# First taps made in another order, the first convolution tile written out by parts, and a share moved ahead of the first down product

## Chip, cores and metric

The kernel runs on one Trainium2 chip, on 8 cores at once. Every core runs the same program on its own slice of the tokens, with no exchange between them. The time of an execution is the device time in microseconds of the slowest of the 8 cores. All times below are microseconds (us) unless marked ns.

## What is computed

One hybrid layer over 4 sequences of 512 tokens with 128 channels, in fp32:

```python
x = x + attn_a(layernorm(x))     # rms norm, W_in, causal convolution with 4 taps, silu, chunked scan, gate, W_out
x = x + ffn(layernorm(x))        # router softmax, top 2 of 8 experts, clipped gated unit, weighted sum
x = x + attn_b(layernorm(x))     # 16 heads, normalised q and k, softmax over the 4 sequences, out_w
x = x + ffn(layernorm(x))
```

The part that the change touches most is the beginning of attn_a: `h = rms(layernorm(x))`, then for each of 256 inner channels a causal convolution over time of `h @ W_x.T` with 4 taps. The kernel folds the taps into the weights: `W_x` times tap k is one matrix `WxT[k]`, and a tile of 128 tokens is the sum over the 4 taps of (tokens shifted by the tap) @ `WxT[k]`. Each such product is made of three fp32r products of rounded parts, HI x HI, HI x LO and LO x HI, so a tile of 256 channels takes 12 products of 256 columns.

## The kernel before, in words

The program of each engine is written out by hand, in order, with semaphores between engines (`pe.wait_ge(name, n)` holds the engine's queue until the count is reached). `pe` is TensorE (PE), `act` ScalarE (ACT), `dve` VectorE (DVE), `pool` GpSimd (POOL), `sp` the DMA queue of SyncE. The transfers lie on SP's queue (x in four groups of four tiles, `wx`, then the larger weights) and on ACT's (taps, `cols`, two small ones).

The beginning goes as follows. PE spreads the tap row over the partitions with two products (L1221, halves 0 and 1), waits for `cols` and makes the small weights `Wm` (L1227). Then come 7 products that are thrown away, `keep_busy(7, ident, ident)` (L1214, L1230), 128 columns each, then `turn(0)` and `turn(1)`, which transpose the first two groups of normalised tokens (L1128, four transposes each), small products (L1235, L1238), 4 more products that are thrown away (L1241), and the convolution (L1133): `conv_tile(0, 0)`, `conv_tile(0, 1)` and so on, with the step-size products (L1165) between the taps of some tiles.

DVE takes the statistics of x (L731 to L743), makes the taps' weights in two halves (L790, `wtap_made`), normalises group 1 (L748), and makes the LO parts: `trailing_taps(half)` for the weights (L805, `wtap_lo`), `trailing_halves(own)` for group 0 (L799, `h0_lo`) and `trailing(1, ...)` for group 1 (L754, `first_rows` and `hT_ready`). ACT scales group 0 (L512), rounds the taps' weights (`rounded_taps`, L516 to L522, `wtap_hi`), rounds group 0 (L525) and group 1 (`rounded(1)`, L532, `hT_hi`), and after `h0_lo` reaches 2 copies `hown` (L538), writes the shifted copies of group 0 (L543), rounds `wB` (L550), copies four masks (L564 to L567) and takes the step sizes through `softplus(HALVES)` (L556 to L560).

From there DVE makes the rates `laR` (L830, L831), POOL multiplies them out into `A2` in four operations (L419, `A2_ready`), and PE takes `A2` in two pairs of products, the differences, one pair for each half g (L1262): the first waits for two of the four operations, the second for all of them. PE's convolution tiles 0 to 5 stand in its queue ahead of the first difference, everything else behind.

`experts(f)` runs twice, in the middle and at the end. There `gate_pair`, `up_pair` and `share` (L1437, spreads the weights of two experts over the partitions) feed ACT and DVE, and `down(q)` (L1445) sums the experts; DVE's `gate_shares(q)` (L1007) waits for `share(q)`.

Of the kernel before, what the change touches and what calls it, by code (L numbers as in the profile page):

```python
# [44 lines left out]
HI, LO = 0, 1  # L45
# [32 lines left out]
def hybrid_layer(nc, x_win, cols_d, taps_d, rows_d, bias_d, wx_d, wdt_d, wzbc_d, wo_d, att_d, gu_d, dn_d, db_d, out):  # L78
    with ExitStack() as ctx:
# [195 lines left out]
        def tokens(a, i, tap):  # L275

            if i < 4:
                return hP[:, a, tap, i * P:(i + 1) * P]
            j, b = divmod(i - 4, NB)
            return hT[:, a, b, CH + j * P + tap:CH + j * P + tap + P]  # L280
# [8 lines left out]
        def conv_bank(n):  # L289
            return pX[n % 3]  # L290
# [197 lines left out]
        def _(act):  # L488
# [25 lines left out]

            scaled(0, 0)
            def rounded_taps(half):  # L516
                act.wait_ge(wtap_made, half + 1)
                k = slice(half * TAPS // 2, (half + 1) * TAPS // 2)
                copy(WxT[:, HI, k, :], wtap[:, k, :], wtap_hi)

            rounded_taps(0)
            rounded_taps(1)  # L522
            act.wait_ge(hT_psum, 1)
            act.wait_ge(col_in, 16)
# [2 lines left out]
            def rounded(g):  # L527
                act.wait_ge(hT_psum, g + 1)
                at = PAD + CH + (g - 1) * P
                copy(hT[:, HI, :, at:at + P], pT[g % 2][:, :].rearrange("p (b l) -> p b l", b=NB), hT_hi, col("gin"))  # L530

            rounded(1)  # L532
            act.wait_ge(wc_psum, 1)
            act.activation(Wc[:, HI, :], pS[:, H:2 * H], ACT.Copy)
            copy(bm[:, :], pS[:, 2 * H:3 * H], wc_hi)
# [181 lines left out]
        def _(dve):  # L717
# [66 lines left out]
            stats(0)  # L784
            stats(1)
            dve.wait_ge(wx_in, 16)
            for half in range(2):
                k = slice(half * TAPS // 2, (half + 1) * TAPS // 2)
                dve.wait_ge(taps_psum, half + 1)
                dve.tensor_tensor(wtap[:, k, :], wx[:, :].unsqueeze(1).to_broadcast([P, TAPS // 2, DI]),  # L790
                                  pX[half][:, :].rearrange("p (t c) -> p t c", t=TAPS // 2),
                                  ALU.mult).then_inc(wtap_made, 1)
# [7 lines left out]
                                         ALU.mult, ALU.subtract).then_inc(h0_lo, 1)  # L800

            def trailing_taps(half):
                dve.wait_ge(wtap_hi, half + 1)
                k = slice(half * TAPS // 2, (half + 1) * TAPS // 2)
                dve.tensor_tensor(WxT[:, LO, k, :], wtap[:, k, :], WxT[:, HI, k, :].bitcast(F32),  # L805
                                  ALU.subtract).then_inc(wtap_lo, 1)

            trailing_taps(0)
            trailing_halves(0)
            trailing(1, slice(0, 2), first_rows)  # L810
            trailing_taps(1)
            trailing_halves(1)
            dve.wait_ge(wc_hi, 1)
            dve.tensor_tensor(Wc[:, LO, :], pS[:, H:2 * H], Wc[:, HI, :].bitcast(F32), ALU.subtract).then_inc(wc_made, 1)
# [311 lines left out]
        def _(pe):  # L1126
# [43 lines left out]
            def conv_tile(n, c, group=None):  # L1170

                i = PAIRS[n][c]
                dst = conv_bank(n)[:, c * DI:(c + 1) * DI] if n < LAST else last_bank[c][:, 0:DI]
                for tap in range(TAPS):
                    if n == 0 and c == 0 and tap % (TAPS // 2) == 0:
                        pe.wait_ge(wtap_lo, tap // (TAPS // 2) + 1)
                    ins = product(dst, lambda a: tokens(a, i, tap), lambda a: WxT[:, a, tap, :], start=tap == 0,
                                  stop=n != LAST and tap == TAPS - 1)
                    if group is not None and tap < TAPS - 1:
                        step_size(4 * group + tap)  # L1180
                if group is not None:
                    step_size(4 * group + TAPS - 1)
                if n == LAST:
                    pe.wait_ge(brow_made, 1)
                    ins = bias_rows(dst, "conv")
                if c or n == LAST:
                    ins.then_inc(x_psum, 1)
# [23 lines left out]
            def keep_busy(n, weights, rows, where=pZ[0]):  # L1211

                for _ in range(n):
                    pe.matmul(where[:, 0:rows.shape[1]], weights, rows, start=True, stop=True)  # L1214


            pe.wait_ge(const_made, 1)
            pe.wait_ge(taps_in, 16)
            for half in range(2):
                c = slice(half * TAPS * DI // 2, (half + 1) * TAPS * DI // 2)  # L1220
                pe.matmul(pX[half][:, :], ones_r[0:1, :].bitcast(F32), taps_row[:, c], start=True,  # L1221
                          stop=True).then_inc(taps_psum, 1)
# [4 lines left out]
                ins = pe.matmul(pS[0:H, k * n:(k + 1) * n], wdt[:, k, :], headmean[:, :], start=True, stop=True)  # L1227
            ins.then_inc(wm_psum, 1)
            pe.wait_ge(ident_made, 1)
            keep_busy(7, ident[:, :], ident[:, :])  # L1230
            turn(0)
            turn(1)
            pe.wait_ge(dt_in, 16)
# [4 lines left out]
                ins = pe.matmul(pS[:, 2 * H + k * n:2 * H + (k + 1) * n], cols[:, at:at + 1].to_broadcast([P, P]),  # L1238
                                headmean[:, :], start=True, stop=True)
            ins.then_inc(wc_psum, 1)  # L1240
            keep_busy(4, ident[:, :], ident[:, :])  # L1241
            pe.wait_ge(wtap_made, 2)
            pe.wait_ge(first_rows, 1)
            pe.wait_ge(halo_ready, 1)
            conv_tile(0, 0)
            conv_tile(0, 1, group=0)
            pe.wait_ge(hT_ready, 1)
            conv_tile(1, 0)
# [151 lines left out]
            def experts(f):  # L1400
# [67 lines left out]
                pe.wait_ge(gub_made, 3)  # L1468
                for t in range(NOWN):
                    pe.matmul([pZ[1], pS][t][:, 0:DM], wT[:, t * P:(t + 1) * P], down_bias[:, :], start=True, stop=False)  # L1470
                pe.wait_ge(dn_in, 16)
                down(0)
                share(3)
                for q in range(1, NQ):
                    down(q)

# [122 lines left out]
```

## Time and profile before

| | |
|---|---|
| median of 3 executions | 118.14 us (116.83 to 118.86) |
| profiled execution, its own time | 116.24 us |
| its span, first to last instruction, slowest core (core 5) | 114.5 us |
| spans of the 8 cores | 112.3 to 114.5 us |
| busy on core 5 | PE 105.8, DVE 72.0, ACT 55.1, POOL 34.4 us |

The profiled execution is one execution, and its time is the span of its slowest core with 1.74 us around it. It is quicker than the three of the median. Busy time is a sum over the span and doesn't say who waits for whom; that is read from the chain of waits and the timeline of single cores.

### The profile page before, as it was taken

How to read it: one execution, taken by the hardware profiler on the slowest of the kernel's cores; microseconds unless marked ns; L12 is line 12 of the kernel's file. 1: busy time of each engine (PE TensorE's matmuls, PEld its weight loads, DVE VectorE, ACT ScalarE, POOL GpSimd, SP SyncE). 2: the span in 40 equal slices, each digit the busy share in tenths (PEclk: the TensorE clock that was granted, in tenths of full speed). 3: DMA queues.
4: the chain of work that ended last, by engine and by line, in shares of the span. 5: the costliest groups of instructions: out<-in, count | busy, mean ns of one | idle time of the engine just before them, and what ended most of it. 6: DMA issues, size and time to landing. Idle time of an engine off the chain costs nothing.

```text
span 114.5 us, 2361 instructions; the slowest of 8 cores (112.3 to 114.5 us)
## 1 busy us (share of the span) xinstructions
PE 105.8 (92%) x892; PEld 96.6 (84%) x892; DVE 72.0 (63%) x220; ACT 55.1 (48%) x127; POOL 34.4 (30%) x68
## 2 busy tenths in 40 slices
PE   0949999999999999999999899999999969999991
PEld 0319899999999998999888698899989968888991
DVE  0369599679381954904655964698626684666962
ACT  0309469952458952027325353998025011159900
POOL 6983145599508050003300150014140000300320
PEclk9999999999999999999999999999999999999999
DMA  2859996000000000000000000000000000000001
GB/s 60 92 110 315 315 287 230 0 0 3 3 0 6 0 0 0 6 0 0 0 6 0 0 0 6 0 0 0 3 0 6 0 0 0 0 0 6 0 0 46
DMA packets 2255, 4.29 MB, mean 37 GB/s; under 512 B 538, under 2 KB 1218, under 8 KB 2116
## 3 DMA queue, kind: packets, MB, share of 16 engines
q1 hardware_dynamic: 1936, 4.04, 12.8%
q8 instruction: 7, 0.11, 0.4%
q10 hardware_dynamic: 308, 0.10, 0.4%
q14 instruction: 4, 0.03, 0.1%
HBM read 4.01 MB, written 0.13 MB: 36 GB/s over the span
## 4 chain that ended last, share of the span: by engine, by line
PE 82%; DVE 7%; DMA 6%; issue 1%; ACT 1%; ACTq 0%; DVEq 0%
PE convA L1133 10%; PE stateEven L1214 10%; PE convB L1133 9%; DMA cols<-in_cols 6%; PE convC L1133 5%; PE stateEven L1206 4%; PE stateOdd L1445 3%; PE small L1445 3%; PE turnA L1133 3%; PE turnB L1133 2%; PE stateOdd L1206 2%; PE convC L1344 2%; PE stateOdd L1133 2%; PE small L1165 2%; PE convB L1527 1%; PE small L1128 1%
## 5 line engine op out<-in xcount | busy, mean ns | idle before, releaser
L356 POOL TENSOR_TENSOR lr<-lv,minus_half 128x1 f32<-128x1 f32 (+1 forms) x10 | 7.6, 756 | 20.6 <-DVE lv L948 16.6
L1133 PE MATMUL convA<-WxT,hT 128*128 128x256 f32 x84 | 12.6, 292 | 0.0
L1214 PE MATMUL stateEven<-WxT 128*128 128x256 f32 x70 | 11.2, 297 | 0.0
L1133 PEld LDWEIGHTS convA<-WxT,hT 128*128 128x128 f32 x84 | 10.9, 189 | 0.2
L1214 PEld LDWEIGHTS stateEven<-WxT 128*128 128x128 f32 x70 | 9.3, 193 | 0.2
L474 POOL TENSOR_SCALAR xc<-xc 128x512 f32<-128x512 f32 x4 | 3.3, 815 | 18.4 <-ACT xc L668 18.4
L731 DVE BATCH_NORM_STATS2 bst<-x 128x6 f32<-128x128 f32 x16 | 3.5, 281 | 5.6 <-DMA x<-in_x 5.6
L593 ACT ACTIVATE xc<-xc 128x512 f32<-128x512 f32 x7 | 4.2, 626 | 5.5 <-DVE xc L781 5.5
L868 DVE TENSOR_TENSOR xs<-xc,dec 128x512 f32<-128x512 f32 x6 | 4.0, 689 | 4.1 <-ACT xc L593 4.1
L1019 DVE TENSOR_TENSOR xc<-xc,xs 128x512 f32<-128x512 f32 (+1 forms) x10 | 5.7, 584 | 0.3
L1133 PE MATMUL convB<-WxT,hT 128*128 128x256 f32 x36 | 5.4, 293 | 0.0
L1206 PE MATMUL stateEven<-xs,h 128*128 128x256 f32 (+1 forms) x16 | 5.0, 404 | 0.0
L1445 PE MATMUL stateOdd<-wdn,xc 128*128 128x128 f32 x32 | 5.0, 278 | 0.0
L419 POOL TENSOR_TENSOR A<-laR,tri 128x512 fp32r<-128x512 f32 x4 | 4.5, 1160 | 1.2 <-DVE laR L831 1.2
L1445 PE MATMUL small<-wdn,xc 128*128 128x128 f32 x32 | 4.9, 275 | 0.0
L1206 PE MATMUL stateOdd<-xs,h 128*128 128x256 f32 (+1 forms) x16 | 4.7, 385 | 0.0
L1221 PE MATMUL convA<-xs,ones_r 1*128 1x512 f32 x2 | 2.1, 1136 | 2.7 <-POOL headmean L351 2.7
L1133 PEld LDWEIGHTS convB<-WxT,hT 128*128 128x128 f32 x36 | 4.6, 189 | 0.0
L1214 PE MATMUL stateEven<-ident 128*128 128x128 f32 x22 | 4.5, 379 | 0.0
L454 POOL TENSOR_TENSOR e<-sz,dec 128x512 f32<-128x512 f32 x1 | 1.1, 1137 | 10.7 <-ACT sz L648 10.7
L1445 PEld LDWEIGHTS stateOdd<-wdn,xc 128*128 128x128 f32 x32 | 4.2, 192 | 0.0
L1445 PEld LDWEIGHTS small<-wdn,xc 128*128 128x128 f32 x32 | 4.2, 192 | 0.0
(326 smaller groups left out, 293.7 us busy)
## 6 DMA issues: line engine op xcount, KB each, us to landing
x<-in_x SPq DMA_DIRECT2D x4, 256.0 KB, 7.3
gu_raw<-in_gu SPq DMA_DIRECT2D x1, 1024.0 KB, 12.0
wzbc<-in_wzbc SPq DMA_DIRECT2D x1, 640.0 KB, 9.9
wdn<-in_dn SPq DMA_DIRECT2D x1, 512.0 KB, 12.3
attw<-in_att SPq DMA_DIRECT2D x1, 256.0 KB, 10.4
wx<-in_wx SPq DMA_DIRECT2D x1, 128.0 KB, 6.7
conv_bias<-in_bias SPq DMA_DIRECT2D x1, 128.0 KB, 7.9
WoT<-in_wo SPq DMA_DIRECT2D x1, 128.0 KB, 11.8
```

What stands on the lines that cost most here:

```text
L356: pool.tensor_tensor(dst, src, minus_half[:, 0:n], ALU.pow).then_inc(done[1], 1)
L419: pool.tensor_tensor(A2[:, a, g, :, :, :], parity(laR[:, a, :].bitcast(F32), g).unsqueeze(3).to_broadcast([P, NOWN, NPAIR, CH]), tri[:, :] ...
L474: pool.tensor_scalar(up[:, e, :], up[:, e, :], GLU_LIMIT + 1.0, 1.0 - GLU_LIMIT, ALU.min, ALU.max).then_inc(clip_ready, 1)
L593: act.activation(x_pair, x_pair, ACT.Silu).then_inc(xc_ready, 1)
L731: ins = dve.bn_stats(bst[:, i, :], x[:, i, :])
L868: dve.tensor_tensor(by_head(xs[:, a:z + 1, :]), by_head(xc[:, a:z + 1, :]), per_head(dec[:, a * H:(z + 1) * H], 2), ALU.mult).then_inc(xs_ ...
L1019: dve.tensor_tensor(av[:, e, c], up[:, e, c], gl[:, e, c], ALU.mult).then_inc(av_ready, 1)
L1133: ins = pe.matmul(dst, left(a), right(b), start=start and n == 0, stop=stop and n == 2, skip_group_check=shared_bank)
L1165: ins = pe.matmul(pS[:, P + 2 * H * i:P + 2 * H * (i + 1)], tokens(a, i, PAD), Wc[:, :, :].rearrange("p a h -> p (a h)"), start=a == HI, s ...
L1206: ins = pe.matmul(sum_bank(b), h[at:at + k, i, :], xs[at:at + k, i, :], start=n == 0, stop=i >= NT - NB, skip_group_check=True)
L1214: pe.matmul(where[:, 0:rows.shape[1]], weights, rows, start=True, stop=True)
L1445: ins = pe.matmul([pZ[1], pS][t][:, 0:DM], av[:, e, t * P:(t + 1) * P], wdn[:, e, :], start=False, stop=e == E - 1)
```

## The change

PE spreads half 1 of the tap row first, DVE makes half 1 (taps 2 and 3) before half 0 (taps 0 and 1), and the LO part of half 1 first too. On ACT the rounding of half 0 moves from before the rounding of token group 0 to behind the rounding of group 1. The first convolution tile (n = 0, c = 0) becomes `first_tile()`, the same 12 products in another order, each part behind the wait for what it reads. Of the products that are thrown away, 7 of 128 columns ahead of `turn(0)` become 2 of 256 columns, which read x and so wait for its first transfer, and the 4 ahead of the convolution go. In `experts`, `share(3)` stands ahead of `down(0)` and of the wait for its weights, no longer behind.

```diff
@@ -514,11 +514,10 @@
 
             scaled(0, 0)
             def rounded_taps(half):
-                act.wait_ge(wtap_made, half + 1)
+                act.wait_ge(wtap_made, 2 - half)
                 k = slice(half * TAPS // 2, (half + 1) * TAPS // 2)
                 copy(WxT[:, HI, k, :], wtap[:, k, :], wtap_hi)
 
-            rounded_taps(0)
             rounded_taps(1)
             act.wait_ge(hT_psum, 1)
             act.wait_ge(col_in, 16)
@@ -530,6 +529,7 @@
                 copy(hT[:, HI, :, at:at + P], pT[g % 2][:, :].rearrange("p (b l) -> p b l", b=NB), hT_hi, col("gin"))
 
             rounded(1)
+            rounded_taps(0)
             act.wait_ge(wc_psum, 1)
             act.activation(Wc[:, HI, :], pS[:, H:2 * H], ACT.Copy)
             copy(bm[:, :], pS[:, 2 * H:3 * H], wc_hi)
@@ -784,9 +784,9 @@
             stats(0)
             stats(1)
             dve.wait_ge(wx_in, 16)
-            for half in range(2):
+            for half in (1, 0):
                 k = slice(half * TAPS // 2, (half + 1) * TAPS // 2)
-                dve.wait_ge(taps_psum, half + 1)
+                dve.wait_ge(taps_psum, 2 - half)
                 dve.tensor_tensor(wtap[:, k, :], wx[:, :].unsqueeze(1).to_broadcast([P, TAPS // 2, DI]),
                                   pX[half][:, :].rearrange("p (t c) -> p t c", t=TAPS // 2),
                                   ALU.mult).then_inc(wtap_made, 1)
@@ -800,15 +800,15 @@
                                          ALU.mult, ALU.subtract).then_inc(h0_lo, 1)
 
             def trailing_taps(half):
-                dve.wait_ge(wtap_hi, half + 1)
+                dve.wait_ge(wtap_hi, 2 - half)
                 k = slice(half * TAPS // 2, (half + 1) * TAPS // 2)
                 dve.tensor_tensor(WxT[:, LO, k, :], wtap[:, k, :], WxT[:, HI, k, :].bitcast(F32),
                                   ALU.subtract).then_inc(wtap_lo, 1)
 
-            trailing_taps(0)
+            trailing_taps(1)
             trailing_halves(0)
             trailing(1, slice(0, 2), first_rows)
-            trailing_taps(1)
+            trailing_taps(0)
             trailing_halves(1)
             dve.wait_ge(wc_hi, 1)
             dve.tensor_tensor(Wc[:, LO, :], pS[:, H:2 * H], Wc[:, HI, :].bitcast(F32), ALU.subtract).then_inc(wc_made, 1)
@@ -1172,8 +1172,6 @@
                 i = PAIRS[n][c]
                 dst = conv_bank(n)[:, c * DI:(c + 1) * DI] if n < LAST else last_bank[c][:, 0:DI]
                 for tap in range(TAPS):
-                    if n == 0 and c == 0 and tap % (TAPS // 2) == 0:
-                        pe.wait_ge(wtap_lo, tap // (TAPS // 2) + 1)
                     ins = product(dst, lambda a: tokens(a, i, tap), lambda a: WxT[:, a, tap, :], start=tap == 0,
                                   stop=n != LAST and tap == TAPS - 1)
                     if group is not None and tap < TAPS - 1:
@@ -1214,9 +1212,36 @@
                     pe.matmul(where[:, 0:rows.shape[1]], weights, rows, start=True, stop=True)
 
 
+            def first_tile():
+
+                i, dst = PAIRS[0][0], conv_bank(0)[:, 0:DI]
+
+                def part(tap, a, b):
+                    pe.matmul(dst, tokens(a, i, tap), WxT[:, b, tap, :], start=tap == PAD and a == b,
+                              stop=tap == 0 and a == LO)
+
+                pe.wait_ge(wtap_made, 2)
+                pe.wait_ge(hT_hi, 1)
+                pe.wait_ge(wtap_lo, 1)
+                part(3, HI, HI)
+                part(3, HI, LO)
+                pe.wait_ge(halo_ready, 1)
+                part(2, HI, HI)
+                part(2, HI, LO)
+                pe.wait_ge(first_rows, 1)
+                part(3, LO, HI)
+                part(2, LO, HI)
+                pe.wait_ge(wtap_hi, 2)
+                part(1, HI, HI)
+                part(0, HI, HI)
+                pe.wait_ge(wtap_lo, 2)
+                for tap in (1, 0):
+                    part(tap, HI, LO)
+                    part(tap, LO, HI)
+
             pe.wait_ge(const_made, 1)
             pe.wait_ge(taps_in, 16)
-            for half in range(2):
+            for half in (1, 0):
                 c = slice(half * TAPS * DI // 2, (half + 1) * TAPS * DI // 2)
                 pe.matmul(pX[half][:, :], ones_r[0:1, :].bitcast(F32), taps_row[:, c], start=True,
                           stop=True).then_inc(taps_psum, 1)
@@ -1227,7 +1252,8 @@
                 ins = pe.matmul(pS[0:H, k * n:(k + 1) * n], wdt[:, k, :], headmean[:, :], start=True, stop=True)
             ins.then_inc(wm_psum, 1)
             pe.wait_ge(ident_made, 1)
-            keep_busy(7, ident[:, :], ident[:, :])
+            pe.wait_ge(x_in[0], 16)
+            keep_busy(2, ident[:, :], x[:, 0:2, :].rearrange("p t c -> p (t c)"))
             turn(0)
             turn(1)
             pe.wait_ge(dt_in, 16)
@@ -1238,11 +1264,7 @@
                 ins = pe.matmul(pS[:, 2 * H + k * n:2 * H + (k + 1) * n], cols[:, at:at + 1].to_broadcast([P, P]),
                                 headmean[:, :], start=True, stop=True)
             ins.then_inc(wc_psum, 1)
-            keep_busy(4, ident[:, :], ident[:, :])
-            pe.wait_ge(wtap_made, 2)
-            pe.wait_ge(first_rows, 1)
-            pe.wait_ge(halo_ready, 1)
-            conv_tile(0, 0)
+            first_tile()
             conv_tile(0, 1, group=0)
             pe.wait_ge(hT_ready, 1)
             conv_tile(1, 0)
@@ -1468,9 +1490,9 @@
                 pe.wait_ge(gub_made, 3)
                 for t in range(NOWN):
                     pe.matmul([pZ[1], pS][t][:, 0:DM], wT[:, t * P:(t + 1) * P], down_bias[:, :], start=True, stop=False)
+                share(3)
                 pe.wait_ge(dn_in, 16)
                 down(0)
-                share(3)
                 for q in range(1, NQ):
                     down(q)
```

## Rows read from the trace of the kernel before

**Rows 1.** Cores: microseconds from first to last instruction, mean granted TensorE clock.

```profile
core 0: 113.5 us, clock 1.000
...
core 5: 114.5 us, clock 1.000
...
core 7: 112.3 us, clock 0.999
```

**Rows 2.** Chain of waits, core 5, its first 17 us: start us, us, what.

```profile
8.32 3.29 PE stateEven L1214 x14
11.61 0.85 PE turnA L1128 x4
...
13.31 0.52 PE small L1235 x2
13.83 0.58 PE small L1238 x4
14.41 1.00 PE stateEven L1214 x8
15.41 1.79 PE convA L1133 x15
```

**Rows 3.** Timeline, A2 and the second difference, core 5, then core 0.

```profile
22.92 4.52 POOL L419 TENSOR_TENSOR A<-laR,tri 128x512 fp32r<-128x512 f32 x4 [1.25 <-DVE laR L831]
27.57 0.42 PEld L1262 LDWEIGHTS turnB<-A,after_half_r 128*128 128x128 f32 x2
...
22.14 4.52 POOL L419 TENSOR_TENSOR A<-laR,tri 128x512 fp32r<-128x512 f32 x4 [1.03 <-DVE laR L831]
26.78 0.30 PEld L1262 LDWEIGHTS turnB<-A,after_half_r 128*128 128x128 f32 x2 [0.31 <-issue]
```

**Rows 4.** Timeline, from hown to laR, core 5, then hown of core 0.

```profile
15.70 0.47 ACT L495 ACTIVATE hown<-turnA,cols 128x256 f32<-128x256 f32 x1 [1.00 <-DVE wgu L799]
20.92 0.23 ACT L556 ACTIVATE dt<-dt 128x32 f32<-128x32 f32 x1
22.67 0.18 DVE L831 TENSOR_TENSOR laR<-logA,laR 128x16 fp32r<-128x16 f32 x1
...
14.93 0.47 ACT L495 ACTIVATE hown<-turnA,cols 128x256 f32<-128x256 f32 x1 [1.28 <-DVE wgu L799]
```

**Rows 5.** Timeline, core 5, what the transposes wait for and feed.

```profile
4.76 0.87 DVE L731 BATCH_NORM_STATS2 bst<-x 128x6 f32<-128x128 f32 x4 [4.76 <-DMA x<-in_x]
8.75 1.63 ACT L512 ACTIVATE h<-x,nm,lr 128x128 f32<-128x128 f32 x4
10.29 1.13 ACT L495 ACTIVATE WxT<-xs 128x512 fp32r<-128x512 f32 x2
10.47 1.11 DVE L748 TENSOR_SCALAR h<-x,mv,lr 128x128 f32<-128x128 f32 x4
13.35 0.69 ACT L495 ACTIVATE hT<-turnB,cols 128x512 fp32r<-128x512 f32 x1 [0.17 <-PE turnB L1128]
14.47 0.79 DVE L805 TENSOR_TENSOR WxT<-xs,WxT 128x512 fp32r<-128x512 f32 x1
```

**Rows 6.** Timeline, core 1, where the first transposes wait for ACT.

```profile
10.73 1.12 PE L1128 MATMUL turnA<-ident,h 128*128 128x128 f32 x4 [0.24 <-ACT h L512]
11.89 0.69 ACT L495 ACTIVATE wgu<-turnA,cols 128x512 fp32r<-128x512 f32 x1 [0.16 <-PE turnA L1128]
12.62 0.69 ACT L495 ACTIVATE hT<-turnB,cols 128x512 fp32r<-128x512 f32 x1
```

**Rows 7.** Chain of waits, core 0, its second four transposes.

```profile
12.07 0.44 PE turnB L1128 x4
```

**Rows 8.** Windows, core 5: busy PE, PEld, DVE, ACT, POOL (instructions), granted clock, DMA, GB/s.

```profile
9.00:10.00 1.00, 1.00 (x7) 1.00 (x6) 0.97 (x5) 1.00 (x4) 0.59 (x1) 1.00 0.91 329
```

**Rows 9.** Timeline, core 5, first experts: the first down, and gate_shares(3).

```profile
77.48 0.66 PE L1445 MATMUL stateOdd<-wdn,xc 128*128 128x128 f32 x4
78.94 0.69 DVE L1007 SCALAR_TENSOR_TENSOR xs<-xs,stateEven 128x512 f32<-128x512 f32 x1 [0.29 <-PE stateEven L1437]
```

## Prediction

> **What bounds the kernel now.** I read four views in this order. First the spans of the cores [rows 1]: they lie 2.2 us apart, 112.3 to 114.5, and the time is that of the last, core 5, so a change helps only as far as it helps the slowest core. Second, the chain of waits of core 5 [rows 2]: from 8.32 on it is PE without a break: 7 thrown-away products (14 records, 3.29 us), transposes, small products, 4 more thrown-away products (1.00), then the first tile at 15.41. By that view alone, whatever PE saves before 15.41 comes off the end.
>
> The third view speaks against this. The second difference needs all four A2 operations of POOL. On core 5 they end at 22.92 + 4.52 = 27.44 and PE's weight load for that difference starts at 27.57; on core 0 they end at 26.66 and the load starts at 26.78, after PE's loads stood idle for 0.31 [rows 3]. The distance is 0.12 to 0.13 on both. And from the end of A2 to the end of the span it is 113.5 - 26.66 = 86.8 on core 0 and 114.5 - 27.44 = 87.1 on core 5 [rows 1, 3]. So PE and POOL arrive together, POOL a little later, and **the end follows A2**. The chain of waits hides that, because PE's stall there is only a tenth or three.
>
> Fourth, what sets A2 [rows 4]: A2 waits for laR (22.67), laR for ACT's softplus (20.92), and ACT stands in an unbroken queue since hown (15.70), which waited 1.00 us for DVE's second `trailing_halves`. From hown to the end of A2 it is 11.74 on core 5 and 26.66 - 14.93 = 11.73 on core 0. Hence the question is not when PE begins the first tile, but **when hown starts**.
>
> **The change part by part, on core 5.** *Fillers ahead of turn(0).* 7 x 128 = 896 columns become 2 x 256 = 512. At the same speed that is 3.29 x 512 / 896 = 1.88 us, so they end at 10.2 and not at 11.61 [rows 2]. But turn(0) needs ACT's scaled tokens, which end at 8.75 + 1.63 = 10.38 [rows 5]. So turn(0) starts at about 10.43 and 1.2 us are saved at this point, not 1.41. The new wait for x holds all of PE's queue, the transposes first, but the statistics read x at 4.76 [rows 5], 3.5 us before the fillers: nothing. If x came last, ACT's scaling would be later still.
>
> *The transposes.* On core 1 the first transposes wait for ACT already: start 10.73, ACT takes them at 11.89, 1.16 later [rows 6]. With that distance group 0 is rounded from 11.59. turn(1) needs the normalised group 1, 10.47 + 1.11 = 11.58 [rows 5], so it starts at 11.63 and ACT rounds group 1 from 12.79, against 13.35. So of the 1.2 us, 0.56 are left here: DVE's normalisation is next late.
>
> *The new order on ACT and DVE.* Half 0 is now rounded behind group 1: 12.79 + 0.69 + 0.57 (half of the 1.13 for two) = 14.05 [rows 5]. Then DVE makes its LO part and after it `trailing_halves(1)`; from the start of that LO part to hown it was 15.70 - 14.47 = 1.23 [rows 4, 5]. So hown starts at 14.05 + 1.23 = 15.28, against 15.70: **0.42 earlier**. The move itself costs about 0.15 of the 0.56, as in the old order the rounding of half 0 was done long before. Bounds: 0.56 if ACT and DVE overlap these steps, 0.3 if DVE takes the second one as slowly as its slowest. The exchange of halves in PE's tap products and on DVE costs nothing, since both halves are spread before DVE asks for either and the sum of DVE's work is the same.
>
> *First tile by parts, no fillers ahead.* The same 12 products. The last four wait for the LO part of half 0, at about 14.05 + 0.8 = 14.85, and the tile then ends at 14.85 + 4 x 0.12 = 15.3 if PE is at its upper speed (1.79 us for 15 products [rows 2]). Before, 12 products from 15.41 ended at 16.85. So PE would gain 1.5 us, of which only 0.42 can be used: the second difference now waits some 1.1 us for POOL. At the lower speed (0.24 each) the tile starts behind the small products, 12.75 + 0.52 + 0.58 = 13.85 (the transposes end 0.04 before ACT takes them, as 13.31 and 13.35 show), and ends at 16.75, 0.1 before its old end. Its gain is then 0.1, and PE is the bound again. The waits inside the tile hold PE's later tiles, which share the same A2 limit. Removing the fillers' 1.00 us therefore has a value between 0 and 1.5 on PE and at most 0.42 at the end.
>
> *Clock.* The granted clock reads 1.00 in all stretches [rows 8], so the level is read from durations: a filler record takes 235 ns in the first group and 125 ns in the second, transposes 212 ns each on core 5 and 110 ns in core 0's second four [rows 2, 7], the two levels of 1.2 and 2.4 GHz. On core 5 the rise falls between 13.83 and 14.41, after 3.29 us of fillers, 1.7 of transposes and 1.1 of small products. After the change fewer fillers and two short gaps stand there. I take the first tile as between the two speeds, which leaves 0.1 to 0.42. The Trainium skill, TensorE: Matmul & The Clock Gate, Part 4: PE-mode transpose, says that the full clock "doesn't engage for transpose-mode". Core 0's second four transposes at 110 ns [rows 7] disagree as far as running at the upper level goes; whether transposes help to bring it about, no row here shows. By that page the first tile would run at the lower level on more cores, which is the second rival below.
>
> *share(3) in front.* The same two products (0.24 us) before instead of behind eight others. PE has no idle time in front of the first down (77.48), and the only one who waits for this share is DVE, 0.29 us [rows 9], which is not on the chain. PE's sum of work stays: 0, between -0.1 and +0.1 for both passes. No DMA is moved, and nothing passes another entry in the queues of SP or POOL; POOL's halo copy comes earlier with DVE's first `trailing_halves`.
>
> Sum on the profiled execution: 116.24 (114.5 span and 1.74 around it) - 0.4 = 115.8. The other cores hardly move: core 1 had no filler to lose [rows 6] and pays the 0.15, core 0 (113.5) at worst the same, both below core 5's new 114.1. The three unprofiled runs have a median of 118.14, 1.9 above the profiled one; the same difference gives **117.7**.
>
> **The rivals.** *More is saved (0.2).* In slower runs the slowest core may be one whose `cols` came later still. Then fillers, not ACT or DVE, start both turns, and the whole 1.41 arrives at hown, less the 0.15: 118.14 - 1.26 = 116.9. For it: fillers bound core 5 but not core 1 [rows 2, 6]. Against: x can be the late transfer just as well.
>
> *The clock rises late (0.2), the case that ends slower.* With c the time of the rise, PE loses (c - 13.85) / 2 from the small products' end on, and has 1.56 us in hand (13.85 against 15.41). It is slower on core 5 from c = 17.0 on; with c = 18.0 it loses 2.1 - 1.56 = 0.5: 118.6. For it: less work ahead of the transposes, and core 5 was still at the lower level at 13.3 even with all fillers [rows 2]. Against: from 13.85 the queue holds dense products alone.
>
> *It doesn't do what it says (0.15).* Where x is late, as on core 1, the transposes start no earlier, and only the later rounding of half 0 is left, 0.15 on hown: 118.3.
>
> **How the numbers follow.** Forecast 117.7 with 0.45. Its own bounds (0.1 to 0.56) give 117.6 to 118.0, the rivals 116.9 to 118.6. The three runs of before lie 2.0 apart, so a median of three may be 0.6 off either way: 116.2 to 119.0 as the range. About 2% (2.4 us) is what a measurement of this kernel can tell from no change; no case reaches it, only scatter with the first or the second rival: faster 0.06, within 0.88, slower 0.06.
>
> **What would show it.** Transposes of the slow cores start right behind ACT's scaling; rounding of group 1 near 12.8; hown about 0.4 earlier on a core with late `cols`, unchanged or later on the others; from hown to the end of A2 still 11.7; PE idle in front of the second difference, by up to a microsecond; from the end of A2 to the end of the span still 86.8 to 87.1. The prediction is wrong if the distance from A2 to the end changes, if PE reaches the difference after A2 because its products take 240 ns until 17 us or later, or if gaps appear around the first down.

## Result and profile after

The change made the kernel slower: 119.85 us median of 4 (119.2 to 121.23) against 118.16 of 4 for the kernel before, ratio 1.0256 with a 95% interval of 1.0201 to 1.0311. The forecast was 117.7 with 116.2 to 119.0. By the medians alone the loss is 1.69 us, or 1.4%. Here and below a ratio leaves out executions set aside as disturbed, among them those over 1.5% above the fastest of their kernel, while a median counts all, so the two can differ by about a per cent.

The spans of the cores of the kernel after answer to [rows 1]; columns as there.

```profile
core 0: 116.4 us, clock 1.000
core 1: 113.9 us, clock 1.000
core 2: 118.0 us, clock 1.000
core 3: 118.3 us, clock 1.000
core 4: 113.4 us, clock 1.000
core 5: 117.2 us, clock 1.000
core 6: 114.0 us, clock 1.000
core 7: 118.7 us, clock 0.971
```

The first thing to see is the split. Cores 1, 4 and 6 take 113.4 to 114.0, as all took before (112.3 to 114.5); the others take 2.4 to 4.7 more than core 6. They run the same program, so the cause is not the amount of work. The chain of waits of core 3, one of the slow ones, answers to [rows 2].

```profile
11.35 1.11 PE turnA L1128 x4
12.46 1.06 PE turnB L1128 x4
13.53 0.52 PE small L1261 x2
14.05 0.94 PE small L1264 x4
14.99 2.77 PE convA L1220 x12
17.76 0.64 PE convA L1133 x3
18.40 0.23 PE small L1165 x2
18.62 0.84 PE convA L1133 x3
```

The first tile's 12 products take 2.77, 231 ns each, and the tiles behind it 0.84 for 3: the lower of the two levels (1.2 and 2.4 GHz). Before, 15 products took 1.79 [rows 2]. When the level rises on this core is read from the windows: us, then busy PE, PEld, DVE, ACT, POOL with the number of instructions that run in the window, granted clock, DMA share, GB/s.

```profile
14.00:16.00 2.00, 2.00 (x10) 2.00 (x10) 1.69 (x5) 1.09 (x5) 1.85 (x6) 1.00 1.00 333
16.00:18.00 2.00, 2.00 (x12) 2.00 (x11) 1.90 (x10) 2.00 (x5) 0.01 (x1) 1.00 1.00 273
...
22.00:24.00 2.00, 2.00 (x11) 2.00 (x11) 1.89 (x11) 1.62 (x6) 0.00 (x0) 1.00 0.00 0
24.00:26.00 2.00, 2.00 (x19) 2.00 (x18) 0.92 (x3) 0.61 (x2) 1.57 (x2) 1.00 0.03 8
```

PE is busy for 2.00 of every 2.00 us, but only 10 to 12 of its instructions run in a window until 24, and 19 behind it. The same window of core 5 before the change:

```profile
16.00:18.00 2.00, 2.00 (x20) 2.00 (x19) 1.87 (x11) 2.00 (x5) 0.00 (x0) 1.00 0.84 284
```

So the level rose at about 24 on core 3, behind 9 us of products without a gap. Core 4 is the only one on which it rose where the prediction supposed, by the start of the first tile. Its timeline answers to [rows 3, 4, 6], that of core 3 stands in the second fence: start, us, engine, line, what, and in brackets the idle time ahead of it with its cause.

```profile
10.44 1.11 PE L1128 MATMUL turnA<-ident,h 128*128 128x128 f32 x4 [0.37 <-ACT h L512]
12.43 0.69 ACT L495 ACTIVATE hT<-turnB,cols 128x512 fp32r<-128x512 f32 x1 [0.15 <-PE turnB L1128]
13.22 1.94 PE L1220 MATMUL convA<-WxT,hT 128*128 128x256 f32 x12
14.79 0.48 ACT L495 ACTIVATE hown<-turnA,cols 128x256 f32<-128x256 f32 x1 [1.02 <-DVE wgu L799]
22.01 4.52 POOL L419 TENSOR_TENSOR A<-laR,tri 128x512 fp32r<-128x512 f32 x4 [1.24 <-DVE laR L831]
26.65 0.30 PEld L1284 LDWEIGHTS turnB<-A,after_half_r 128*128 128x128 f32 x2 [0.66 <-issue]
```

```profile
9.00 2.07 PE L1212 MATMUL stateEven<-x,ident 128*128 128x256 f32 x4
11.35 1.11 PE L1128 MATMUL turnA<-ident,h 128*128 128x128 f32 x4 [0.27 <-ACT h L512]
13.56 0.69 ACT L495 ACTIVATE hT<-turnB,cols 128x512 fp32r<-128x512 f32 x1 [0.37 <-PE turnB L1128]
15.92 0.47 ACT L495 ACTIVATE hown<-turnA,cols 128x256 f32<-128x256 f32 x1 [0.65 <-DVE wgu L799]
24.43 4.07 POOL L419 TENSOR_TENSOR A<-laR,tri 128x512 fp32r<-128x512 f32 x4 [2.64 <-DVE laR L831]
31.43 0.42 PEld L1284 LDWEIGHTS turnB<-A,after_half_r 128*128 128x128 f32 x2
```

On core 4 everything goes as forecast: hown to the end of A2 is 14.79 to 26.53, 11.74; the second difference starts 0.12 behind, PE having been idle for 0.66; 113.4 - 26.65 = 86.75 are left. On core 3 A2 ends at 28.50 and PE reaches the difference at 31.43, 2.93 later and without idle time: **PE is the bound again**. A2 itself is late too, since the convolution feeds the step sizes (hown to its end is 12.58). From the difference on it is 118.3 - 31.43 = 86.87, as on core 4 and as before, 114.5 - 27.57 = 86.93 on core 5 [rows 1, 3]. But for core 7, the whole loss is made before the second difference. By core, after the change, with c the time of the rise as the windows' counts and the products' durations show it:

| core | first tile starts | c, about | second difference | first tile to difference | rest of span |
|---|---|---|---|---|---|
| 4 | 13.22 | 12.3 | 26.65 | 13.43 | 86.75 |
| 1 | 13.30 | 16.2 | 27.01 | 13.71 | 86.89 |
| 6 | 13.47 | 16.4 | 27.11 | 13.64 | 86.89 |
| 0 | 14.64 | 20.3 | 29.55 | 14.91 | 86.85 |
| 7 | 15.12 | 20.3 | 29.79 | 14.67 | 88.91 |
| 5 | 13.78 | 22 to 23 | 30.31 | 16.53 | 86.89 |
| 2 | 14.43 | 24 | 31.03 | 16.60 | 86.97 |
| 3 | 14.85 | 24 | 31.43 | 16.58 | 86.87 |

The price follows c. Core 4's own PE work takes 13.43 - 0.66 = 12.77; core 3 takes 3.81 more, where (24 - 14.85) / 2 = 4.6 less some 0.4 of waits inside core 4's first tile would give 4.2. Core 7's rest is longer for another reason, told at the end.

### The profile page after: what moved, and what is told of

Its sections match the earlier page's. It is cut to its first block, busy times and chain, and to the rows that moved or that the text cites. A ratio compares the mean times of both kernels' runs of the same rounds, so it can differ in the third digit from the quotient of the medians.

```text
span 118.7 us, 2325 instructions; the slowest of 8 cores (113.4 to 118.7 us)
## 1 busy us (share of the span) xinstructions
PE 109.3 (92%) x874; PEld 99.3 (84%) x874; DVE 70.8 (60%) x220; ACT 55.1 (46%) x127; POOL 33.8 (29%) x68
## 4 chain that ended last, share of the span: by engine, by line
PE 82%; DMA 6%; DVE 5%; ACT 2%; ACTq 1%; issue 1%; DVEq 0%
PE convA L1133 10%; PE stateEven L1212 9%; PE convB L1133 9%; DMA bias<-in_bias 6%; PE convC L1133 5%; PE stateEven L1204 4%; PE small L1467 3%; PE stateOdd L1467 3%; PE turnA L1133 3%; PE turnB L1133 2%; PE convA L1220 2%; PE stateOdd L1204 2%; PE convB L1549 2%; PE small L1165 2%; PE convC L1366 2%; PE stateOdd L1133 2%
## 5 line engine op out<-in xcount | busy, mean ns | idle before, releaser
L1212 PE MATMUL stateEven<-WxT 128*128 128x256 f32 x70 | 13.0, 331 | 0.0
L1133 PE MATMUL convA<-WxT,hT 128*128 128x256 f32 x72 | 12.0, 307 | 0.0
L1212 PEld LDWEIGHTS stateEven<-WxT 128*128 128x128 f32 x70 | 10.9, 225 | 0.2
L1133 PEld LDWEIGHTS convA<-WxT,hT 128*128 128x128 f32 x72 | 10.3, 204 | 0.2
L1246 PE MATMUL convB<-xs,ones_r 1*128 1x512 f32 x2 | 2.1, 1136 | 2.7 <-POOL headmean L351 2.7
L445 POOL TENSOR_TENSOR M<-M,tri 128x512 f32<-128x512 f32 x2 | 2.5, 1290 | 5.5 <-DVE xc L781 5.5
## 6 DMA issues: line engine op xcount, KB each, us to landing
gu_raw<-in_gu SPq DMA_DIRECT2D x1, 1024.0 KB, 11.7
```

What stands on the lines that cost most here:

```text
L445: pool.tensor_tensor(M[:, g, :, :], M[:, g, :, :], tri[:, :].unsqueeze(1).to_broadcast([P, NOWN * NPAIR, CH]), ALU.mult).then_inc(M_ready, 1)
L1133: ins = pe.matmul(dst, left(a), right(b), start=start and n == 0, stop=stop and n == 2, skip_group_check=shared_bank)
```

## Experiments

In the expectations, theory 1 is that the thinner fillers let TensorE's level rise late; theory 2 puts the loss into the new order, a third into the moved share, and rival 1b into the wait for x or the other operand. Theory A, in the later ones, is that the end follows A2, theory B that PE alone bounds the beginning. The first four runs answer by halves of the change.

**Fillers alone**, in the kernel before:

```diff
-            keep_busy(7, ident[:, :], ident[:, :])
+            pe.wait_ge(x_in[0], 16)
+            keep_busy(2, ident[:, :], x[:, 0:2, :].rearrange("p t c -> p (t c)"))
...
-            keep_busy(4, ident[:, :], ident[:, :])
```

> The kernel before with the change of the thrown-away products alone: 2 of 256 columns that wait for x for the 7 of 128 ahead of the first transposes, and none for the 4 ahead of the convolution. Theory 1 (TensorE stays at its lower level, because less work stands ahead of the convolution): as slow as the changed kernel, a ratio of 1.015 to 1.035, with convolution products of about 230 ns on several cores until 16 to 24 us. Theory 2 (the new order of rounding and of the parts of the first tile makes PE wait): no loss here, 0.99 to 1.00, since the order is the old one.

Measured 118.72 against 116.45, ratio 1.0279 (1.0216 to 1.0343): as large a loss as the whole change, within the two intervals. From 16 to 18 us 12 to 14 PE instructions run on five of the eight cores and 19 on three.

**The rest alone**: the kernel after with both groups of fillers as they were.

```diff
-            pe.wait_ge(x_in[0], 16)
-            keep_busy(2, ident[:, :], x[:, 0:2, :].rearrange("p t c -> p (t c)"))
+            keep_busy(7, ident[:, :], ident[:, :])
...
+            keep_busy(4, ident[:, :], ident[:, :])
             first_tile()
```

> The changed kernel with both groups of thrown-away products as before (7 and 4 of 128 columns); the new order of the taps, the first tile by parts and the moved share stay. Theory 1: back to the time of before, 0.995 to 1.005, convolution products of 120 ns from the first tile on; hown some 0.15 us later against the rounding of group 1 than before, so perhaps +0.1 us. Theory 2: slow, 1.015 or more.

Measured 116.84, ratio 1.0039 (1.0003 to 1.0075). The order of taps, the first tile by parts and the share bring nothing, and cost next to nothing.

**Only the 7 back**, not the 4:

```diff
-            pe.wait_ge(x_in[0], 16)
-            keep_busy(2, ident[:, :], x[:, 0:2, :].rearrange("p t c -> p (t c)"))
+            keep_busy(7, ident[:, :], ident[:, :])
```

> The changed kernel with the 7 products of 128 columns ahead of the first transposes back, but without the 4 ahead of the convolution. Theory 1: the level rises before or within the first tile on most cores, and PE reaches the second difference up to 1 us earlier and waits there for A2: 0.99 to 1.005. If the 4 were needed too for the rise, 1.01 to 1.03. Theory 2: 1.015 or more.

Measured 116.43, ratio 1.0033 (1.0006 to 1.006). This kernel differs from the one after by this edit alone, so **the first group of fillers is the cause** (its amount, its operand or its wait for x, which the next runs take apart), and the second group, 1.00 us of PE's time [rows 2], can go for nothing lost and nothing won.

**The share alone**, in the kernel before:

```diff
+                share(3)
                 pe.wait_ge(dn_in, 16)
                 down(0)
-                share(3)
```

> The kernel before with share(3) ahead of the first down product alone. Every theory of the beginning: no change, 0.997 to 1.003, since PE has no idle time there and DVE's gate_shares(3) is not waited for. A third theory, that the moved share takes part in the loss (a gap around the first down in either pass), expects 1.005 or more.

Measured 116.64, ratio 1.0054 (1.002 to 1.0087). The half per cent doesn't come from the share: from the second difference to the end it is 86.72 to 86.92 on its cores and 86.72 to 86.93 on those before, and this stretch holds both places of the share. The wait of 0.29 that [rows 9] show is gone; here core 6 of this kernel, no bracket behind the last line:

```profile
77.86 0.45 PE L1437 MATMUL stateEven<-wT,sel_r 128*128 128x256 f32 x2
78.15 0.61 PE L1445 MATMUL stateOdd<-wdn,xc 128*128 128x128 f32 x4
78.95 0.68 DVE L1007 SCALAR_TENSOR_TENSOR xs<-xs,stateEven 128x512 f32<-128x512 f32 x1
```

What the half per cent is then, the profile shows only as the spread of the beginning between cores: on core 6 the first tile starts at 15.08 and the level rises only at about 16. The medians, 116.64 and 116.45, lie 0.2% apart.

**How much, which and where.** Next came the amount of filler work, its operand and its place. A third product of 256 columns in the kernel after:

```diff
-            keep_busy(2, ident[:, :], x[:, 0:2, :].rearrange("p t c -> p (t c)"))
+            keep_busy(3, ident[:, :], x[:, 0:2, :].rearrange("p t c -> p (t c)"))
```

> The changed kernel with 3 thrown-away products of 256 columns for 2, one size changed. Theory 1 (the rise of the level hangs on the work ahead of the transposes): fewer cores at the lower level in the convolution, between the changed kernel and the one with 7 products, a ratio to before of 1.002 to 1.015. Rival 1b (it is the wait for x or the other operand that matters, not the amount): no better than the changed kernel, 1.02 or more.

Measured 117.7 against 117.77, ratio 1.0037 (0.9973 to 1.0102). One product, 0.85 us of PE's time (the fillers take 2.93 for 2.08), gives the loss back as far as the interval can tell, with two cores of eight still at 12 from 16 to 18.

The 4 fillers back in front of the first tile, the 2 kept:

```diff
+            keep_busy(4, ident[:, :], ident[:, :])
             first_tile()
```

> The changed kernel with the 4 products of 128 columns ahead of the first tile back, and the 2 of 256 columns ahead of the transposes as changed. Theory 1: the 4 stand behind the transposes and small products, where PE had dense convolution products anyway; on a core that is at the lower level they take 0.94 us and raise it hardly sooner, so it stays slow, 1.015 to 1.03. If the 4 were what raised the level before: 1.00 to 1.01.

Measured 118.89, ratio 1.0219 (1.0168 to 1.0271). As much filler work as with the third product and more, but behind the transposes: no help. They run at the lower level themselves, 1.9 to 2 us where [rows 2] had 1.00 (the 0.94 expected was too little), and the first tile comes at 15 to 16.

The same 512 columns as four products that don't read x:

```diff
-            pe.wait_ge(x_in[0], 16)
-            keep_busy(2, ident[:, :], x[:, 0:2, :].rearrange("p t c -> p (t c)"))
+            keep_busy(4, ident[:, :], ident[:, :])
```

> The changed kernel with 4 thrown-away products of 128 columns on the identity, without the wait for x, for the 2 of 256 columns on x: the same 512 columns. Theory 1 (the amount of work ahead counts): as slow as the changed kernel, 1.015 to 1.03. Rival 1b (the wait for x, or x as operand, counts): 1.00 to 1.01.

Measured 119.63 against 118.06, ratio 1.0159 (1.0075 to 1.0243). Neither the wait for x nor the operand makes the loss: without both it stays, though the interval alone still touches the rival's 1.01, and with both it goes as soon as a third product is there. What is left is the amount ahead of the transposes. It is not the gap behind the fillers either: on core 0 of the kernel after PE goes from them to the transposes without one over 0.15 us and the level rises at 20.3, on core 4 there is one of 0.37 and it rises at 12.3.

The 7 fillers earlier, ahead of the wait for `cols`, in the kernel before, with two copies of ACT (`Wm`, `brow`) behind the taps' roundings so that nothing of ACT's waits for them:

```diff
+            pe.wait_ge(ident_made, 1)
+            keep_busy(7, ident[:, :], ident[:, :])
             pe.wait_ge(col_in, 16)
...
-            pe.wait_ge(ident_made, 1)
-            keep_busy(7, ident[:, :], ident[:, :])
```

> The kernel before with its 7 thrown-away products moved ahead of the wait for cols, into time in which PE has nothing to do, and with ACT's two copies that wait for cols and bias moved behind the rounding of the taps, so that they don't hold ACT's scaling of group 0. Theory 1 with theory A: the level rises about when the transposes start, these start right behind the scaling on every core, hown starts 0.4 to 1 us earlier on the slow cores, and the end follows: 0.985 to 0.995, span from the second difference on 86.8. If the rise came later, because PE then has nothing to do between the 7 products and the transposes: 1.00 to 1.02. If the end didn't follow A2 and hown: 1.00.

Measured 118.58 against 118.06, ratio 1.0107 (1.0039 to 1.0175): under 2%, and no gain where 0.985 to 0.995 was expected, though the fillers are the same. The same edit in the kernel after (7 ahead of `cols` in place of 2 behind it):

> The changed kernel with 7 products of 128 columns ahead of the wait for cols instead of its 2, and the same two copies of ACT moved behind the rounding of the taps. Theory 1 with theory A: faster than before by as much as hown moves, 0.985 to 0.995, and much the same as the kernel before with the same move, since PE's lead in the first tile only waits for A2; the missing 4 products cost nothing unless the level has not risen by the first tile (then 1.00 to 1.02).

Measured 119.21, ratio 1.0142 (1.0075 to 1.0208). Core 0 of this kernel shows one reason, in the timeline and in the windows:

```profile
6.43 3.36 PE L1212 MATMUL stateEven<-ident 128*128 128x128 f32 x14
10.08 0.66 PE L1128 MATMUL turnA<-ident,h 128*128 128x128 f32 x4
12.40 0.66 PE L1128 MATMUL turnB<-ident,h 128*128 128x128 f32 x4 [1.66 <-DVE h L748]
14.12 2.91 PE L1220 MATMUL convA<-WxT,hT 128*128 128x256 f32 x12
```

```profile
12.00:14.00 2.00, 1.60 (x10) 1.42 (x10) 1.52 (x5) 1.22 (x3) 0.52 (x3) 0.85 1.06 403
14.00:16.00 2.00, 2.00 (x11) 2.00 (x11) 1.94 (x6) 1.09 (x5) 1.47 (x5) 0.50 0.93 315
...
22.00:24.00 2.00, 2.00 (x13) 2.00 (x12) 1.89 (x10) 1.84 (x6) 0.31 (x1) 0.59 0.00 0
24.00:26.00 2.00, 2.00 (x20) 2.00 (x19) 0.21 (x1) 0.00 (x0) 2.00 (x3) 1.00 0.04 8
```

The level had risen: four transposes in 0.66 at 10.08, against 1.11 on core 3 above. Then PE waited 1.66 us for DVE's normalised group 1, the level fell (0.85, then 0.50 granted), and the convolution ran at 230 to 240 ns a product until past 23. So the place of the fillers counts beside their amount: **here the gap between them and the convolution took back what they had brought**. Behind the wait for `cols` they ended right at the transposes. The gap is not the only reason: on core 3 of the same run PE is busy without one from 6 us on, and the level still rises only between 22 and 24.

**ACT's softplus ahead of the four mask copies** tests the other half of the prediction, that the end follows A2. In the kernel before:

```diff
+            softplus(HALVES, own_z, own_ln)
             act.wait_ge(const_made, 2)
...
-            softplus(HALVES, own_z, own_ln)
```

> The kernel before with ACT's first softplus ahead of the four mask copies instead of behind them, nothing else. Theory A (the end follows the end of A2, PE arrives only 0.1 to 0.35 us before it): A2 ends about 0.8 us earlier against hown (10.9 for 11.7 us), PE's stall at the second difference goes, and the time falls by 0.1 to 0.3 us, 0.997 to 0.999. Theory B (PE alone bounds the beginning, A2 only happens to end near it): 1.000, and no stall was there to lose. Were A2 the bound with much PE time in hand, it would be 0.993.

Measured 117.5, ratio 1.0011 (0.9946 to 1.0077). Core 0 of it, beside [rows 3]:

```profile
14.67 0.48 ACT L495 ACTIVATE hown<-turnA,cols 128x256 f32<-128x256 f32 x1 [1.28 <-DVE wgu L799]
19.09 0.23 ACT L556 ACTIVATE dt<-dt 128x32 f32<-128x32 f32 x1 [0.28 <-DVE dt L766]
21.24 4.52 POOL L419 TENSOR_TENSOR A<-laR,tri 128x512 fp32r<-128x512 f32 x4 [0.34 <-DVE laR L831]
26.29 0.42 PEld L1262 LDWEIGHTS turnB<-A,after_half_r 128*128 128x128 f32 x2
```

A2 ends at 25.76, 11.09 behind hown and not 11.73, and PE arrives at 26.29 without idle time. The stall of 0.1 to 0.35 is gone and no more, as PE was only that far ahead. Cores 3 and 4 of this profile took 116.3 and 116.6: with all the fillers of before, their level rose late as well (11 instructions from 16 to 18, in the table below).

**Joined.** The kernel after with the 7 fillers back and the softplus early:

> The changed kernel with the 7 products of 128 columns back, none ahead of the convolution, and the early softplus. Theory A: PE is 0.5 to 1 us ahead at the second difference there, so an A2 that ends 0.8 us earlier is worth most of that: span from the second difference on still 86.8, and 0.4 to 0.9 % less than the kernel with 7 products alone, 0.993 to 0.999 against before. Theory B: as that kernel, 1.003.

Measured 119.92 (117.39 to 126.28), ratio 1.0143 (0.9924 to 1.0361): inconclusive. The kernel after with the fillers ahead of `cols` and the softplus early:

> The same as the last with ACT's first softplus ahead of the four mask copies. Theory A: PE's lead of 0.5 to 1 us at the second difference is freed, as A2 ends 0.8 us earlier against hown: 0.3 to 0.8 % less than without it, 0.978 to 0.992. If PE has no lead there, no difference.

Measured 119.44 against 118.06, ratio 1.0025 (0.9943 to 1.0107): the 0.978 to 0.992 expected didn't come. In its profile 11 to 13 PE instructions run from 16 to 18 on six of the eight cores.

The last three take the two ACT copies by themselves. In the kernel before:

```diff
-            act.wait_ge(wm_psum, 1)
-            copy(Wm[:, :], pS[0:H, 0:H], wm_made)
-            act.wait_ge(bias_in, 16)
-            act.wait_ge(heads_zero, 2)
-            copy(brow[0:1, 0:DI], bias[:, 0:DI], brow_hi)
...
             rounded_taps(1)
+            act.wait_ge(wm_psum, 1)
+            copy(Wm[:, :], pS[0:H, 0:H], wm_made)
+            act.wait_ge(bias_in, 16)
+            act.wait_ge(heads_zero, 2)
+            copy(brow[0:1, 0:DI], bias[:, 0:DI], brow_hi)
```

> The kernel before with ACT's two copies that wait for cols and bias behind the rounding of the taps, and all thrown-away products where they were. Theory 1: the loss of the kernel with 7 products moved ahead came from the moved products (PE idle next to the transposes, level down), so here there is none: 0.990 to 1.000, a gain on cores where bias lands late, none where the 7 products end after the scaling anyway. If the moved copies themselves cost (ACT's later steps pushed back): 1.005 to 1.015.

Measured 118.04 against 118.11, ratio 1.0114 (1.0042 to 1.0185). The medians don't differ. In five of its six executions one core spans 116.3 to 116.5 and all the rest at most 115.5; in the profiled one it is core 6, whose level rises only at about 19.6. The kernel before has executions with such a core too, so a loss by the copies isn't shown. With the softplus early as well:

> The same with ACT's first softplus ahead of the mask copies too. Theory A: PE's stall at the second difference (0.1 to 0.35 us) goes: 0.001 to 0.003 less than without it, no more, as PE is the next bound; the span from the second difference on stays 86.8 to 86.9.

Measured 117.92, ratio 0.9992 (0.994 to 1.0045): 1.2% below the last, four times what was expected at most, and by the medians 0.1%. The gap between the two ratios is thus not the softplus's. And the kernel after with the 7 fillers in their old place, the 4 left out and the copies moved:

> The changed kernel with its 7 products of 128 columns back in their old place, none ahead of the convolution, and the two copies moved. Theory 1: near before, 0.995 to 1.005, as the kernel with 7 products alone; single cores whose level rises late may cost 1 to 2 us in some executions. If PE's lead from the first tile by parts were worth something by itself: 0.990.

Measured 116.55, ratio 0.9988 (0.995 to 1.0026): the best version of the change, no different from the kernel before by the ratio. No version is shown to beat it.

One count joins the runs: PE instructions that run from 16 to 18 us, cores 0 to 7 of each profile, some 18 to 21 at the upper level and 11 to 14 at the lower.

| kernel | fillers ahead of the transposes | counts |
|---|---|---|
| before | 7 x 128 | 20 20 19 20 20 20 20 18 |
| only the 7 back | 7 x 128 | 20 20 20 21 13 18 19 19 |
| softplus early | 7 x 128 | 19 20 20 11 11 19 19 19 |
| third product | 3 x 256 | 12 20 21 19 19 12 20 20 |
| after | 2 x 256 | 12 18 12 12 19 12 18 11 |
| four small | 4 x 128 | 16 12 18 17 12 21 11 11 |
| two and four | 2 x 256 | 14 13 12 12 15 12 15 11 |

The 7 products make a late rise rare and don't rule it out. In the nine profiles that have them in their old place, 8 of 72 cores stand at 14 or less; in the four with 512 columns there instead (after, fillers alone, two and four, four small), 20 of 32 do.

## Why the prediction was wrong

*The end follows A2: right, while PE is in time.* The rest of the span was 86.8 to 87.0 behind the second difference on seven of eight cores, and on core 4 PE stood idle for 0.66 before it. The softplus experiment took A2 out of the way and found PE 0.1 to 0.35 behind, as [rows 3] had it.

*Transposes behind ACT's scaling, 11.7 from hown to A2, the later rounding of half 0: right; hown 0.42 earlier: not shown.* The transposes wait for ACT's h on cores 3 and 4. From the rounding of group 1 to hown it is 2.36 (12.43 to 14.79, core 4; 13.56 to 15.92, core 3) against 2.23 on core 1 before (12.62 [rows 6] to 14.85) and 2.35 on core 5 [rows 4, 5]: a cost of 0.01 to 0.13, where 0.15 was put. Distance 11.74 on core 4; 12.58 on core 3, where the level was low, which the prediction had not foreseen. The start of hown lies at 14.37 to 16.19 over the cores, before at 13.63 to 15.70; `cols` landed later in this execution too (its products start at 7.28 to 8.82, before at 6.43 to 8.11), so a gain on hown can't be read from it.

*share(3) at nothing: right*, by the stretch behind the second difference.

*The clock: wrong, and this is the step that failed.* The prediction said of it: "I take the first tile as between the two speeds, which leaves 0.1 to 0.42." Its sum took the upper end, 0.4. On one core of eight the rise came before the tile, at about 12.3; on the other seven the tile was made at the lower speed to its end or nearly so, and on five the next tiles too. The lead that the shorter fillers and the first tile by parts give on PE was there at the start (even core 3's first tile stands at 14.99 in the chain of waits, core 5's before at 15.41 [rows 2]) and was lost behind it. The prediction had named the sign: PE reaching the difference after A2 because its products take 240 ns until 17 us or later.

The mechanism itself was on the table, as the second rival, "The clock rises late", with 0.2. Its formula was good: PE loses half the time from the small products to the rise. What failed was its size. The rival took c = 18.0 and so 0.5 us; measured were 20.3 to 24 on five cores. By the same formula core 3, whose small products end at 14.99 and which so has 15.41 - 14.99 = 0.42 in hand, loses (24 - 14.99) / 2 - 0.42 = 4.1; its second difference came 31.43 - 27.57 = 3.86 later than core 5's before. The reason for so early a c was the sentence "from 13.85 the queue holds dense products alone", read as if dense products brought the rise about soon. Core 3 disproves it: PE busy 2.00 of 2.00 us, and 9 us at the lower level. So the rival's bound had no row behind it: on the cores that it read the trace of before shows a rise only behind 3.29 us of fillers and some transposes, never behind convolution products. With its end open, the case of slower by over 2% would have had to take most of that rival's 0.2.

The Trainium skill, TensorE: Matmul & The Clock Gate, Part 4: PE-mode transpose, was weighed with its remark that the full clock "doesn't engage for transpose-mode". Its direction (on more cores the first tile runs at the lower level) is what came, but the same eight transposes stand in the kernel before. The runs still disagree as to running at the upper level, with four transposes in 0.66 us. A rise doesn't need them: on core 3 of the kernel before it came with the fillers, ahead of the first transposes, which take 0.64.

```profile
8.18 3.35 PE L1214 MATMUL stateEven<-ident 128*128 128x128 f32 x14
11.32 0.64 PE L1128 MATMUL turnA<-ident,h 128*128 128x128 f32 x4
```

Whether they help to bring one about elsewhere stays open, as no run leaves them out.

Shown by the runs: the first group of fillers is the cause, by its amount, and neither its operand nor its wait, nor the second group, the order of taps or the share. Not shown: why cores of one kernel rise at times as far apart as 12.3 and 24, and why some rise late with all 7 in place.

## What to carry to other kernels

Products that are thrown away can carry the kernel: before thinning them, look on every core at where the level rises and what ran before it, and price their loss with the rise far behind, not at the next dense stretch. Look at several executions too, as single cores can rise late in any of them. Fillers did best here right in front of the work that they are for; with gaps of 1.00 and 1.66 us behind them their effect was lost again. When cores that run one program split into two groups, compare the counts of PE instructions in equal windows before looking at waits.

## What the hardware showed beyond that

*The granted clock reads 1.00 in the first low phase.* On core 3 it is 1.00 from 14 to 24 with products of 230 ns, while in the kernel with the fillers moved ahead it reads 0.50 for the same speed once the level had risen and fallen. In the beginning the level is seen in counts and durations alone.

*A risen level fell behind a gap of 1.66 us* (above), and behind 1.00 on core 1 of the kernel before with the fillers ahead (granted 0.54 from 14 to 16).

*Single cores fall late in the span.* Core 7 of the kernel after, windows as above:

```profile
90.00:92.00 2.00, 2.00 (x19) 2.00 (x19) 1.23 (x6) 0.56 (x2) 0.00 (x0) 0.96 0.03 8
92.00:94.00 2.00, 2.00 (x11) 1.96 (x10) 0.35 (x2) 0.00 (x0) 0.00 (x0) 0.50 0.00 0
...
96.00:98.00 2.00, 2.00 (x12) 2.00 (x11) 1.93 (x6) 0.00 (x0) 0.00 (x0) 0.50 0.00 0
98.00:100.00 2.00, 2.00 (x17) 2.00 (x17) 0.12 (x1) 0.28 (x1) 0.00 (x0) 0.83 0.00 0
```

PE is busy throughout and the granted clock is 0.50 for nearly 7 us. It costs 88.91 - 86.87 = 2.04 of the span. It came on 5 of 136 profiled cores, in five versions of the changed kernel; what brings it isn't known. It made core 7 the slowest of the profile after, 0.4 longer than core 3.
